# Two graph layers on one core: the key weights reloaded in two halves, the next h turned earlier, two quarter sums first, and the last pair's sums between results

## The chip, the cores and the metric

One core of a Trainium2 chip runs the whole program. The metric is the device time in microseconds (us) of one execution, as the median of several runs.

## The reference, cut to what matters

There are 64 graphs of 256 nodes with 512 features each, and two residual layers. The first is an attention weighted by the adjacency matrix, the second a mean over neighbours followed by one linear map. All of it is float32.

```python
h = relu(layernorm(x))                                  # x: (64, 256, 512)
q, k, v = h @ Wq.T + bq, h @ Wk.T + bk, h @ Wv.T + bv
weight = adj * exp(q @ k.T)                             # adj: (64, 256, 256)
x = x + (weight / weight.sum(-1)) @ v

g = relu(layernorm(x))
agg = (adj @ g) / max(adj.sum(-1), 1e-6)
x = x + relu(concat([g, agg], -1) @ W.T)                # W: (512, 1024)
```

## The kernel before, in words

**Tiles and rounds.** The graphs go in 32 pairs, a pair being four tiles of 128 nodes by 512 features. The loop is a software pipeline, written out by hand for each engine with semaphores. In round i TensorE does layer 0 of pair i up to the values, then layer 1 of pair j = i - 1, then the weighted sums of pair i. `first_step`, `step`, `last_step` and `final_step` are the start, the rounds, round 31 and the last pair's layer 1.

**Products.** Each float32 operand is split into a high part (ScalarE rounds it, `x_h`) and a low part (VectorE or GpSimd subtracts, `x_l`). A product is three matmuls, high by high, high by low and low by high, in lines 501 to 503. So every product needs a chain: a copy by ScalarE, then a subtraction by another engine, then TensorE.

**Order on TensorE in a round.** `kp` (keys times a matrix folded from Wq and Wk, kept in `n_h`, `n_l`), `v(0)`, the scores, `v(1..3)`, then seven products p0 to p6 of layer 1 with the aggregations `az` between them, then `sum_weights` and `av`. The seven products are a scheme of the Strassen kind: the left parts are A11, A12, A22 and the sums S1, S2, S3, S4 of quarters of g; p0 uses A11, p1 A12, p2 S1, p3 S2, p4 S3, p5 A22, p6 S4. S1 = quarter(1,0) + quarter(1,1), S3 = quarter(0,0) - quarter(1,0), S2 = S1 - quarter(0,0), S4 = quarter(0,1) - S2. VectorE makes the sums (`combine_s1` and so on, line 1157), ScalarE the high part (`high_part`, line 847), GpSimd the low part (`low_part`, line 394). The high and low parts of S1, S2, S3 and A22 lie in `hT_h`, `hT_l`, which layer 0 of pair i has read by then.

**One buffer for two sets of weights.** `n_h` and `n_l` (128 x 4 x 512 each) hold the key weights for `kp`, and between rounds the weights T1 (first half, for p2) and T2 (second half, for p3). `load_t` fetches T1 and T2 from `t_store` after `kp`; `load_n` fetches the key weights back from `n_store` after p3. `kp` of the next round waits for that (`n_loaded`).

**Turning h and g.** A transposed tile is made by VectorE in 32 x 32 blocks into `blocks` (`turn`, line 1053), stored to DRAM, and loaded back with the blocks exchanged into `turned`, once per half g of the pair (`store_blocks`, `load_turned`). `blocks` holds one half, so the second half is turned when the first is stored. `move_h` does it for the next pair's h, `move_g` for layer 1's g. From `turned`, ScalarE and GpSimd make `hT_h`, `hT_l` (`high_hT`, `low_hT`), which `kp` of the next round needs.

**Queues.** All transfers are issued by SyncE, in the written order. In a round: `load_x`, `move_g`, `load_t`, `move_h`, `load_n`, `store_out`, `load_adj`, `load_adjT`. A wait in this list holds back all that stands behind it.

**The round's end on VectorE.** `sum_ha0` and `layer1_result` (lines 1193, 1203, 1207) finish layer 1 after p6, `sum_inverses` and `finish_layer0` (line 1215) finish layer 0; line 1215 overwrites a tile of `x1` and so waits for its transfer to `out` (`out_stored`). The last pair (`final_step`) first waits for its adjacency matrix and sums its rows (`degrees`, line 1092), and then makes S1 to S4.

## Time and the profile before

| | |
|---|---|
| time, median of 3 runs | 2011.45 us (2009.27 to 2016.32) |
| the profiled execution: time, span | 2019.18 us, 2017.1 us |
| TensorE, matmul busy | 1919.7 us, 95% of the span |
| VectorE busy | 1601.1 us, 79% |
| ScalarE busy | 860.3 us, 43% |
| GpSimd busy | 1078.5 us, 53% |
| TensorE's mean granted clock | 0.986 of full |
| DMA | 370.69 MB, 184 GB/s over the span |

The profile is one execution, slower than the three timed ones by some 0.4%. The time holds 2.1 us beside the span. TensorE is busy almost throughout, so a change can gain what TensorE waits for, and what its clock loses. Which wait that is, and what ends last when it is taken away, has to be read from a round.

### The profile page before, as it was taken

What the parts mean: (1) busy time and instruction counts of PE and PEld (TensorE: products, weight loads), DVE (VectorE), ACT (ScalarE), POOL (GpSimd) and SP (SyncE); (2) the same over time, 40 slices, a digit from 0 to 9 for tenths busy, and PEclk for the clock granted to TensorE, in tenths of its full rate; (3) what the DMA queues carried; (4) which work ended last, traced back from release to release, by engine and by line L of the source; (5) the groups of instructions that cost most, each with busy time, mean ns of one, the idle gap of its engine ahead of it and who ended that gap; (6) DMA issues with size and microseconds to landing.
All of it is one profiled execution on the core that took longest, in us unless ns stands there. A gap on an engine that the chain in (4) does not pass through costs nothing.

```text
span 2017.1 us, 29172 instructions
## 1 busy us (share of the span) xinstructions
PE 1919.7 (95%) x8956; PEld 1584.5 (79%) x8956; DVE 1601.1 (79%) x2649; ACT 860.3 (43%) x1453; POOL 1078.5 (53%) x1066
## 2 busy tenths in 40 slices
PE   8899999999999999999999999999999999999996
PEld 5777887778877878878788787788778787887785
DVE  6888888787778788778877778877887877887865
ACT  4444444344443444443344443444444444443442
POOL 5655555465554565554555654655645655555542
PEclk9999999999999999999999999999999999999998
DMA  6455456555456455555554565554565554655531
GB/s 214 159 196 193 170 180 217 177 177 203 164 195 211 174 197 186 178 198 190 189 200 161 187 218 177 177 201 163 198 194 190 198 179 170 212 194 190 198 115 63
DMA packets 182241, 370.69 MB, mean 184 GB/s; under 512 B 16976, under 2 KB 114256, under 8 KB 166352
## 3 DMA queue, kind: packets, MB, share of 16 engines
q1 hardware_dynamic: 182224, 370.48, 54.1%
q8 instruction: 9, 0.15, 0.0%
q14 instruction: 8, 0.07, 0.0%
HBM read 266.60 MB, written 103.81 MB: 184 GB/s over the span
## 4 chain that ended last, share of the span: by engine, by line
DVE 23%; DMA 23%; PE 19%; POOL 15%; issue 9%; ACT 6%; SPq 4%; DVEq 1%; POOLq 0%; ACTq 0%
DMA turned_store<-blocks 10%; DMA n_l<-n_store 8%; PE bank L501 6%; PE bank L502 6%; PE bank L503 6%; DVE y L1157 6%; DMA out<-x 4%; POOL g_l L394 4%; POOL w_l L237 3%; SPq L259 3%; DVE blocks L1053 3%; POOL w L239 2%; POOL rs L373 2%; POOL hT_l L394 2%; ACT hT_h L847 2%
## 5 line engine op out<-in xcount | busy, mean ns | idle before, releaser
L389 POOL TENSOR_TENSOR hT_l<-turned,hT_h 128x512 fp32r<-128x512 f32 x122 | 171.8, 1429 | 303.7 <-ACT hT_h L807 303.7
L1053 DVE STREAM_TRANSPOSE blocks<-h 128x512 f32<-128x512 f32 x252 | 167.3, 693 | 171.6 <-DMA turned_store<-blocks 146.0
L501 PE MATMUL bank<-hT_h,n_h 128*128 128x512 f32 x512 | 210.9, 412 | 57.0 <-DMA n_l<-n_store 55.9
L237 POOL TENSOR_TENSOR w_l<-w,w_h 128x512 fp32r<-128x512 f32 x62 | 80.7, 1301 | 310.7 <-ACT w_h L840 310.7
L385 POOL TENSOR_TENSOR xb<-x_in,bv_b 128x512 f32<-128x512 f32 x128 | 165.4, 1295 | 77.7 <-DVE x L1215 73.4
L502 PE MATMUL bank<-hT_l,n_h 128*128 128x512 f32 x512 | 206.7, 404 | 0.0
L503 PE MATMUL bank<-hT_h,n_l 128*128 128x512 f32 x512 | 206.1, 403 | 0.0
L826 ACT ACTIVATE kz_h<-bank,kp_bias 128x512 fp32r<-128x512 f32 x128 | 86.7, 679 | 273.0 <-PE bank L503 271.4
L501 PE MATMUL bank<-wv_h,hT_h 128*128 128x512 f32 x512 | 199.7, 390 | 0.1
L502 PE MATMUL bank<-wv_l,hT_h 128*128 128x512 f32 x512 | 199.6, 390 | 0.0
L503 PE MATMUL bank<-wv_h,hT_l 128*128 128x512 f32 x512 | 199.2, 389 | 0.0
L501 PEld LDWEIGHTS bank<-hT_h,n_h 128*128 128x128 f32 x512 | 100.3, 196 | 90.5 <-DMA n_l<-n_store 65.6
L501 PE MATMUL bank<-mix_h,g_h 128*128 128x512 f32 x384 | 149.4, 389 | 0.0
L502 PE MATMUL bank<-mix_l,g_h 128*128 128x512 f32 x384 | 149.4, 389 | 0.0
L503 PE MATMUL bank<-mix_h,g_l 128*128 128x512 f32 x384 | 149.4, 389 | 0.0
L501 PE MATMUL bank<-hT_h,kz_h 128*128 128x256 f32 x512 | 144.9, 283 | 2.3 <-DVE kz_l L1138 2.3
L1207 DVE SCALAR_TENSOR_TENSOR x<-y,x 128x512 f32<-128x512 f32 x124 | 142.6, 1150 | 4.3
L503 PE MATMUL bank<-hT_h,kz_l 128*128 128x256 f32 x512 | 144.9, 283 | 0.0
L502 PE MATMUL bank<-hT_l,kz_h 128*128 128x256 f32 x512 | 144.9, 283 | 0.0
L807 ACT ACTIVATE hT_h<-turned 128x512 fp32r<-128x512 f32 x124 | 71.3, 624 | 143.4 <-DMA turned<-turned_store 143.2
L801 ACT ACTIVATE h<-x,rs 128x512 f32<-128x512 f32 x124 | 94.4, 809 | 87.2 <-POOL rs L379 87.2
L801 ACT ACTIVATE h<-x_in,rs 128x512 f32<-128x512 f32 x132 | 100.1, 806 | 65.8 <-POOL rs L379 65.5
(144 smaller groups left out, 5464.5 us busy)
## 6 DMA issues: line engine op xcount, KB each, us to landing
turned_store<-blocks SPq DMA_DIRECT2D x126, 512.0 KB, 3.4
turned<-turned_store SPq DMA_DIRECT2D x504, 128.0 KB, 2.8
x_in<-x SPq DMA_DIRECT2D x32, 1024.0 KB, 5.2
n_h<-t_store SPq DMA_DIRECT2D x31, 1024.0 KB, 5.8
n_l<-t_store SPq DMA_DIRECT2D x31, 1024.0 KB, 7.8
out<-x SPq DMA_DIRECT2D x124, 256.0 KB, 6.8
n_h<-n_store SPq DMA_DIRECT2D x30, 1024.0 KB, 6.6
n_l<-n_store SPq DMA_DIRECT2D x30, 1024.0 KB, 9.4
```

The source lines that it names most:

```text
L237: engine.tensor_tensor(w_l[:, g], w[:, g], w_h[:, g].bitcast(F32), ALU.subtract).then_inc(w_split, 1)
L385: pool.tensor_tensor(xb[:, t, :], x_in[:, t, :], bv_b[:, :], ALU.add).then_inc(xb_done, 1)
L389: pool.tensor_tensor(by_blocks(hT_l, t), turned_tile(t), by_blocks(hT_h, t).bitcast(F32), ALU.subtract).then_inc(hT_split, 1)
L394: pool.tensor_tensor(part_blocks(part_l[m]), part_source(m), part_blocks(part_h[m]).bitcast(F32), ALU.subtract).then_inc(part_split, 1)
L501: pe.matmul(dst, lh, rh, start=first, stop=False, skip_group_check=more)
L502: pe.matmul(dst, lh, rl, start=False, stop=False, skip_group_check=more)
L503: mm = pe.matmul(dst, ll, rh, start=False, stop=last, skip_group_check=more)
L801: nc.scalar.activation(h[:, t, :], src[:, t, :], ACT.Relu, bias=rs[n][:, 1, t:t + 1], scale=rs[n][:, 0, t:t + 1]).then_inc(h_done[n], 1)
L826: nc.scalar.activation(kz_h[:, dt, :], bank[KP_BANK[dt]][:, :], ACT.Identity, bias=kp_bias[:, dt:dt + 1]).then_inc(kp_high, 1)
L1053: nc.vector.transpose(blocks[:, :, :, t % NT, :].rearrange("p j c b -> p c j b"), h[:, t, :].rearrange("p (c j b) -> p c j b", c=DT, b=Q)) ...
L1157: nc.vector.tensor_tensor(dst, a, b, op).then_inc(combined, 1)
L1207: nc.vector.scalar_tensor_tensor(out=place[:, t, :], in0=y[:, :], scalar=0.0, in1=place[:, t, :], op0=ALU.max, op1=ALU.add).then_inc(x2_do ...
```

## The change

`load_n` is split in two: the first half of the key weights is fetched as soon as p2 has read T1, the second when p3 has read T2. Both stand in SyncE's list ahead of the second half of the next pair's h. VectorE turns the first half of that h right after S1 and S3, between two evictions of v, and the second half after S4. ScalarE and GpSimd make the parts of S1 and S3 ahead of other work (two tiles of `relu_norm` and the last eviction of v on ScalarE, `split_w` of the second graph on GpSimd). In the first step the low part of the weights' sum goes ahead of two mixes on GpSimd, and VectorE alternates `low_kp` with the next pair's statistics. For the last pair, its adjacency matrix is fetched into `blocks` early, and S1 to S4 are made between the results of the pair before, in a part of `xb`.

```diff
@@ SyncE
-            def load_n(j):
-                sp.wait_ge(p_psum, PER_PAIR * j + products_done(3, 1))
-                sp.dma_start(n_h[:, :, :].bitcast(F32), n_d[0]).then_inc(n_loaded, 16)
-                sp.dma_start(n_l[:, :, :].bitcast(F32), n_d[1]).then_inc(n_loaded, 16)
+            def load_n(j, p):
+                half = slice(2 * (p - 2), 2 * (p - 1))
+                sp.wait_ge(p_psum, PER_PAIR * j + products_done(p, 1))
+                sp.dma_start(n_h[:, half, :].bitcast(F32), n_d[0, :, half, :]).then_inc(n_loaded, 16)
+                sp.dma_start(n_l[:, half, :].bitcast(F32), n_d[1, :, half, :]).then_inc(n_loaded, 16)
...
                 load_t(i)
-                move_h(i + 1)
-                load_n(j)
+                store_blocks(0, 0, h_turned, T * i + NT, h_stored)
+                load_n(j, 2)
+                load_n(j, 3)
+                store_blocks(0, 1, h_turned, T * (i + 1), h_stored)
+                load_turned(0, 0, h_moved)
+                sp.wait_ge(h_stored[1], 16 * (i + 1))
+                load_turned(0, 1, h_moved)
                 store_out(j, x1)
...
                 move_g(i)
+                sp.dma_start(adj_last, adj_d[i]).then_inc(adj_loaded, 16)
                 store_out(j, x1)
-                load_adj(i)
@@ GpSimd: first_step, step
+                low_sum(0)
                 mix(wh_raw[1], wh_raw[1], wh_raw[0])
                 pool.wait_ge(mixed, 3)
                 mix(wz_raw[1], wz_raw[1], wh_raw[1])
-                low_sum(0)
-                low_mix(T2)
                 for t in range(NT):
                     low_hT(1, t)
+                low_mix(T2)
...
                 scale_and_shift(0, i + 1, 1)
+                low_part(j, S1)
+                low_part(j, S3)
                 split_w(pool, i, 1)
-                for m in (S1, S3, S2, A22, S4):
+                for m in (S2, A22, S4):
                     low_part(j, m)
@@ ScalarE: step
                 high_v(i, 2)
+                act.wait_ge(v_psum, T * (i + 1))
+                act.wait_ge(combined, 4 * j + 1)
+                high_part(j, S1)
+                act.wait_ge(combined, 4 * j + 2)
+                high_part(j, S3)
                 relu_norm(0, x_in, i + 1, 2)
                 relu_norm(0, x_in, i + 1, 3)
                 high_v(i, 3)
-                act.wait_ge(combined, 4 * j + 1)
-                high_part(j, S1)
                 act.wait_ge(sum_psum, i)
                 copy_p0(j, 0)
-                act.wait_ge(combined, 4 * j + 2)
-                high_part(j, S3)
                 copy_p0(j, 1)
@@ VectorE: step, last_step, final_step
                 combine_s3(j)
                 low_v(i, 2)
+                dve.wait_ge(g_stored[1], 16 * (j + 1))
+                turn_h(i + 1, 0)
                 low_v(i, 3)
                 combine_s2(j)
                 sum_z(j, 0)
                 sum_z(j, 1)
                 low_z(j, 0)
+                low_z(j, 1)
                 combine_s4(j)
-                low_z(j, 1)
-                dve.wait_ge(h_done[0], T * (i + 1) + NT)
-                dve.wait_ge(g_stored[1], 16 * (j + 1))
-                turn(0, h_turned)
-                dve.wait_ge(part_split, 7 * j + S4)
-                turn(1, h_turned)
+                dve.wait_ge(part_split, 7 * j + A22)
+                turn_h(i + 1, 1)
                 key_bias_of(i + 1, 0)
-                turn_h(i + 1, 1)
...
                 layer1_result(j, 1, LAST_AZ_BANK[1], x1)
+                combine_s1(i)
+                combine_s3(i)
                 layer1_result(j, 2, LAST_AZ_BANK[2], x1)
+                combine_s2(i)
                 layer1_result(j, 3, LAST_AZ_BANK[3], x1)
+                combine_s4(i)
...
                 degrees(j)
-                dve.wait_ge(x2_done, T * j)
-                combine_s1(j)
-                combine_s3(j)
-                combine_s2(j)
-                combine_s4(j)
                 sum_z(j, 0)
```

Line numbers in the rows of the changed program are its own (line 253 became 258, 1157 became 1177, 847 became 864, and so on).

**SyncE's list in a round**, from the store of the next h's first half on. Before:

```order
L253 DMA turned_store<-blocks 128x1024
L257 REGISTER_ALU
L259 DMA turned<-turned_store 32x4x256 x4
L252 REGISTER_ALU
L253 DMA turned_store<-blocks 128x1024
L259 DMA turned<-turned_store 32x4x256 x4
L284 ISA
L285 DMA n_h<-n_store 128x2048
L286 DMA n_l<-n_store 128x2048
```

The same place of the changed program:

```order
L258 DMA turned_store<-blocks 128x1024
L292 ISA
L293 DMA n_h<-n_store 128x1024
L294 DMA n_l<-n_store 128x1024
L292 REGISTER_ALU
L293 DMA n_h<-n_store 128x1024
L294 DMA n_l<-n_store 128x1024
L258 DMA turned_store<-blocks 128x1024
L263 DMA turned<-turned_store 32x4x256 x4
L351 REGISTER_ALU
L263 DMA turned<-turned_store 32x4x256 x4
```

The reload of the key weights moved ahead of the second store and of all eight loads of the next h, in four pieces of half the size.

**VectorE in a round, around S1, S3 and S2** (`y` holds S1 and then S2; bank0 and bank1 hold v(2) and v(3)). Before:

```order
L1157 TENSOR_TENSOR y<-turned 128x512
L1164 REGISTER_ALU
L1157 TENSOR_TENSOR turned<-turned 128x4x128
L1050 TENSOR_TENSOR v_l<-bank0,v_h 128x512
L1050 TENSOR_TENSOR v_l<-bank1,v_h 128x512
L1168 ISA
L1157 TENSOR_TENSOR y<-y,turned 128x512
```

The same place of the changed program:

```order
L1177 TENSOR_TENSOR y<-turned 128x512
L1184 REGISTER_ALU
L1177 TENSOR_TENSOR turned<-turned 128x4x128
L1070 TENSOR_TENSOR v_l<-bank0,v_h 128x512
L1073 STREAM_TRANSPOSE blocks<-h 128x4x4x32 x2
L1070 TENSOR_TENSOR v_l<-bank1,v_h 128x512
L1188 ISA
L1177 TENSOR_TENSOR y<-y,turned 128x512
```

Two transposes of the next h now stand ahead of S2 on VectorE. On ScalarE the last eviction of v, which `v_l<-bank1` waits for, moved behind the copies of S1 and S3.

**VectorE at the end**, from the third result of pair 30 to the first sum of pair 31's z. Before:

```order
L1203 SCALAR_TENSOR_TENSOR y<-bank7,deg_inv,w 128x512
L1207 SCALAR_TENSOR_TENSOR x1<-y,x1 128x512
L1203 SCALAR_TENSOR_TENSOR y<-bank3,deg_inv,w 128x512
L1207 SCALAR_TENSOR_TENSOR x1<-y,x1 128x512
L1092 TENSOR_REDUCE deg<-w 128x4
L1094 TENSOR_SCALAR deg<-deg 128x4
L1096 RECIPROCAL deg_inv<-deg 128x4
L1157 TENSOR_TENSOR y<-turned 128x512
L1157 TENSOR_TENSOR turned<-turned 128x4x128
L1157 TENSOR_TENSOR y<-y,turned 128x512
L1157 TENSOR_TENSOR y<-turned,y 128x512
L1178 TENSOR_TENSOR z_full<-bank5,z_full 128x512
```

The same place of the changed program:

```order
L1177 TENSOR_TENSOR xb<-turned 128x512
L1177 TENSOR_TENSOR turned<-turned 128x4x128
L1223 SCALAR_TENSOR_TENSOR y<-bank7,deg_inv,w 128x512
L1227 SCALAR_TENSOR_TENSOR x1<-y,x1 128x512
L1177 TENSOR_TENSOR xb<-xb,turned 128x512
L1223 SCALAR_TENSOR_TENSOR y<-bank3,deg_inv,w 128x512
L1227 SCALAR_TENSOR_TENSOR x1<-y,x1 128x512
L1177 TENSOR_TENSOR xb<-turned,xb 128x512
L1112 TENSOR_REDUCE deg<-blocks 128x4
L1114 TENSOR_SCALAR deg<-deg 128x4
L1116 RECIPROCAL deg_inv<-deg 128x4
L1198 TENSOR_TENSOR z_full<-bank5,z_full 128x512
```

The four sums moved from behind the degrees to between the results, and the degrees now stand behind S4.

## Rows read from the trace of the kernel before

**Rows 1.** Waits of TensorE: total us, times, longest.

```profile
PE bank L501 <- DMA n_l<-n_store: 55.9, 30, 3.0
PE bank L501 <- POOL hT_l L394: 15.0, 15, 7.8
...
PE bank L587 <- POOL sum_l L407: 3.2, 1, 3.2
...
PE bank L501 <- DMA n_l<-t_store: 2.0, 5, 0.6
...
PE bank L501 <- DVE v_l L1050: 1.6, 1, 1.6
```

**Rows 2.** TensorE's timeline: start, duration, instruction, [idle before <- releaser]; `kp` starts, first and last.

```profile
134.72 0.50 PE L501 MATMUL bank<-hT_h,n_h 128*128 128x512 f32 x1 [2.34 <-DMA n_l<-n_store]
...
1911.07 0.72 PE L501 MATMUL bank<-hT_h,n_h 128*128 128x512 f32 x1 [2.52 <-DMA n_l<-n_store]
```

**Rows 3.** Granted clock (third from the right), DMA share, GB/s around one `kp` start.

```profile
990.00:993.00 3.00, 0.13 (x1) 0.00 (x0) 1.44 (x1) 0.00 (x0) 0.89 (x1) 0.99 0.89 343
993.00:996.00 3.00, 2.83 (x7) 2.26 (x8) 2.05 (x4) 0.00 (x0) 1.16 (x1) 0.50 0.71 215
```

**Rows 4.** SyncE's timeline, one round: the issue of `n_l`.

```profile
1106.39 0.43 SPq L286 DMA_DIRECT2D n_l<-n_store  x1
```

**Rows 5.** TensorE, one round: p6's second half, `kp`, p3, p6's second half, `kp`.

```profile
1042.72 0.39 PE L501 MATMUL bank<-mix_h,g_h 128*128 128x512 f32 x1
...
1054.53 0.50 PE L501 MATMUL bank<-hT_h,n_h 128*128 128x512 f32 x1 [1.63 <-DMA n_l<-n_store]
...
1091.30 0.49 PE L501 MATMUL bank<-n_h,hT_h 128*128 128x512 f32 x1 [0.73 <-POOL hT_l L394]
...
1103.71 0.39 PE L501 MATMUL bank<-mix_h,g_h 128*128 128x512 f32 x1
...
1115.83 0.50 PE L501 MATMUL bank<-hT_h,n_h 128*128 128x512 f32 x1 [1.93 <-DMA n_l<-n_store]
```

**Rows 6.** VectorE, the same round: layer 0's result, S1, v(3), S2, two transposes.

```profile
1055.34 0.75 DVE L1215 SCALAR_TENSOR_TENSOR x<-bank,sum_inv,xb 128x512 f32<-128x512 f32 x1 [0.84 <-DMA out<-x]
...
1081.95 0.67 DVE L1157 TENSOR_TENSOR y<-turned 128x512 f32<-128x512 f32 x1
...
1085.48 0.69 DVE L1050 TENSOR_TENSOR v_l<-bank,v_h 128x512 fp32r<-128x512 f32 x1 [1.52 <-ACT v_h L796]
1087.38 1.77 DVE L1157 TENSOR_TENSOR y<-y,turned 128x512 f32<-128x512 f32 x1 [1.20 <-POOL hT_l L394]
...
1098.92 1.30 DVE L1053 STREAM_TRANSPOSE blocks<-h 128x512 f32<-128x512 f32 x2 [1.42 <-DMA turned_store<-blocks]
```

**Rows 7.** ScalarE, the same round: two tiles of the next h, S2's high part.

```profile
1083.44 1.52 ACT L801 ACTIVATE h<-x_in,rs 128x512 f32<-128x512 f32 x2 [1.83 <-POOL rs L379]
...
1089.17 0.63 ACT L847 ACTIVATE hT_h<-y 128x512 fp32r<-128x512 f32 x1 [1.72 <-DVE y L1157]
```

**Rows 8.** GpSimd, the same round: S2's low part, the next h's last two low parts.

```profile
1089.88 1.28 POOL L394 TENSOR_TENSOR hT_l<-y,hT_h 128x512 fp32r<-128x512 f32 x1 [1.29 <-ACT hT_h L847]
...
1110.15 3.00 POOL L389 TENSOR_TENSOR hT_l<-turned,hT_h 128x512 fp32r<-128x512 f32 x2 [3.75 <-ACT hT_h L807]
```

**Rows 9.** Issues on the DMA queue: KB each, median us to landing.

```profile
turned_store<-blocks SPq DMA_DIRECT2D x126, 512.0 KB, 3.4
...
out<-x SPq DMA_DIRECT2D x124, 256.0 KB, 6.8
...
n_l<-n_store SPq DMA_DIRECT2D x30, 1024.0 KB, 9.4
```

**Rows 10.** The last pair: its degrees on VectorE.

```profile
1980.83 1.22 DVE L1092 TENSOR_REDUCE deg<-w 128x4 f32<-128x1024 f32 x1 [4.32 <-DMA w<-adj]
```

**Rows 11.** The last pair on TensorE: p2 and the first `az`.

```profile
1985.12 0.79 PE L501 MATMUL bank<-n_h,hT_h 128*128 128x512 f32 x1 [7.76 <-POOL hT_l L394]
...
1995.38 0.47 PE L501 MATMUL bank<-kz_h,at_h 128*128 128x512 f32 x1 [2.45 <-DVE kz_l L1050]
```

More of the change, by code:

```diff
@@ L131, in gnn_layers @@
         turned = sb("turned", [P, G, P // Q, DT, NT, Q])
+        adj_last = blocks[:, :, :, :, :].rearrange("p j c t b -> p (j c t b)").rearrange("p (t n) -> p t n", n=nodes)
         turned_w = turned[:, :, :, :, :, :].rearrange("p g i c t b -> p (g i c t b)").rearrange("p (t o) -> p t o", o=dim)
@@ L224, in quarter, with is_last, staged, part_source @@
             return turned[:, g, :, 2 * k:2 * k + 2, :, :].rearrange("p i c t b -> p i (c t) b")
-        def staged():
-            return y[:, :].rearrange("p (i k b) -> p i k b", i=P // Q, b=Q)
-        def part_source(m):
-            return {A11: quarter(0, 0), A12: quarter(0, 1), A22: quarter(1, 1), S3: quarter(1, 0)}.get(m, staged())
+        def is_last(j):
+            return isinstance(j, int) and j == PAIRS - 1
+        def staged(j):
+            place = xb[:, 0, :] if is_last(j) else y[:, :]
+            return place.rearrange("p (i k b) -> p i k b", i=P // Q, b=Q)
+        def part_source(j, m):
+            return {A11: quarter(0, 0), A12: quarter(0, 1), A22: quarter(1, 1), S3: quarter(1, 0)}.get(m, staged(j))
         def part_blocks(part):
@@ L254, in store_blocks, with load_turned @@
                              blocks[:, :, :, :, :].rearrange("p j c t b -> p (j c t b)")).then_inc(stored[g], 16)
-            def load_turned(k, g, stored, count, moved):
-                sp.wait_ge(stored[g], 16 * count)
+            def load_turned(k, g, moved):
                 for jj in range(P // Q):
@@ L264, in move_h @@
                     store_blocks(0, g, h_turned, T * (i - 1) + NT * (g + 1), h_stored)
-                    load_turned(0, g, h_stored, i, h_moved)
+                    sp.wait_ge(h_stored[g], 16 * i)
+                    load_turned(0, g, h_moved)
             def move_g(j):
@@ L269, in move_g @@
                     store_blocks(1, g, g_turned, T * j + NT * (g + 1), g_stored)
-                    load_turned(1, g, g_stored, j + 1, g_moved)
+                    sp.wait_ge(g_stored[g], 16 * (j + 1))
+                    load_turned(1, g, g_moved)
             def store_t(k, done):
@@ L488, in final_step @@
                 low_part(j, A12)
+                for m in (S1, S3, S2, A22):
+                    low_part(j, m)
                 low_at(j)
-                for m in (S1, S3, S2, A22, S4):
-                    low_part(j, m)
+                low_part(j, S4)
             steps(pool, first_step, step, last_step, final_step)
@@ L551, in all_kp @@
                 if not is_first(i):
-                    pe.wait_ge(n_loaded, 32 * (i - 1))
+                    pe.wait_ge(n_loaded, 64 * (i - 1))
                 kp(i, 0)
@@ L874, in first_step @@
                 high_kp(0, 1)
+                high_kp(0, 2)
                 act.wait_ge(mixed, 1)
                 high_mix(T3)
-                high_kp(0, 2)
+                high_kp(0, 3)
                 act.wait_ge(key_bias_done, T)
@@ L880, in first_step @@
                 relu_norm(0, x_in, 1, 1)
-                high_kp(0, 3)
                 relu_norm(0, x_in, 1, 2)
@@ L894, in first_step @@
                 high_sum(0)
+                high_v(0, 2)
+                high_v(0, 3)
+                act.wait_ge(v_psum, T)
+                for t in range(NT):
+                    high_hT(1, t)
                 act.wait_ge(mixed, 3)
@@ L897, in first_step @@
                 high_mix(T2)
-                high_v(0, 2)
-                high_v(0, 3)
-                act.wait_ge(v_psum, T)
-                for t in range(T):
+                for t in range(NT, T):
                     high_hT(1, t)
@@ L1026, in final_step @@
                 high_part(j, S3)
+                act.wait_ge(adjT_loaded, 16 * (j + 1))
+                act.wait_ge(az_psum, T * j)
+                high_at(j)
                 act.wait_ge(combined, 4 * j + 3)
@@ L1037, in final_step @@
                 copy_u2(j, 1)
-                act.wait_ge(deg_done, 3 * j + 1)
+                act.wait_ge(y_done, T * j)
                 copy_u3(j, 0)
@@ L1160, in combine_s1 @@
                 dve.wait_ge(g_moved[1], 64 * (j + 1))
-                combine(staged(), quarter(1, 0), quarter(1, 1), ALU.add)
+                combine(staged(j), quarter(1, 0), quarter(1, 1), ALU.add)
             def combine_s3(j):
@@ L1168, in combine_s2 @@
                 dve.wait_ge(part_split, 7 * j + S1)
-                combine(staged(), staged(), quarter(0, 0), ALU.subtract)
+                combine(staged(j), staged(j), quarter(0, 0), ALU.subtract)
             def combine_s4(j):
                 dve.wait_ge(part_split, 7 * j + S2)
-                combine(staged(), quarter(0, 1), staged(), ALU.subtract)
+                combine(staged(j), quarter(0, 1), staged(j), ALU.subtract)
             def sum_z(j, r):
@@ L1251, in first_step @@
                     key_bias_of(0, t, ahead=False)
-                for g in range(G):
-                    layer0_stats(1, g)
-                for dt in range(DT):
-                    low_kp(0, dt)
+                low_kp(0, 0)
+                low_kp(0, 1)
+                layer0_stats(1, 0)
+                low_kp(0, 2)
+                layer0_stats(1, 1)
+                low_kp(0, 3)
                 turn_h(1, 0)
```

9 lines of the change are left out of this document (3 added, 6 removed).

## Prediction

> **What bounds the kernel now.** I read the waits of TensorE first, since it is busy for 95% of the span and every other engine for less. One wait stands out: 55.9 us in 30 waits, one in each round, of `kp` for the key weights' reload `n_l<-n_store`; the next, 15.0 us in 15 waits, is for a low part made by GpSimd, and half of that is one wait of 7.8 us [rows 1]. Then I read the timeline of `kp` starts: from the first shown to the last are 1776.35 us and 29 rounds, so 61.25 us a round [rows 2]. Last I took one round apart, the one from 1054.53 to 1115.83, which at 61.30 us is near the mean [rows 5].
>
> In that round TensorE waits 1.93 us for the reload and 0.73 us for S2 ahead of p3; the rest, 61.30 - 1.93 - 0.73 = 58.64 us, is its own work [rows 5]. That is the floor. Some waits cost more than their length: after 3 us in which TensorE worked for 0.13, the granted clock is 0.50 for the next 3 us, the lower of its two levels (1.2 instead of 2.4 GHz), which costs 1.5 us of work [rows 3].
>
> The reload is late because of its place on the queue, not its length alone: its `n_l` is issued at 1106.39, 15.1 us after p3 began, and lands 9.4 us later in the median, hence 24.5 us after p3's start [rows 4, 5, 9]. TensorE would be ready for `kp` at 1115.83 - 1.93 = 1113.90, 22.6 us after it.
>
> Now the point on which the forecast turns: a second loop is nearly as long as the round. From the end of p6's first half (1042.72) VectorE finishes layer 1 and layer 0, g is turned, moved and summed, and S1 begins at 1081.95: 39.23 us, of which 0.84 us is the wait of `x1` for its transfer to `out` [rows 5, 6]. From S1's start to the end of S2's low part (1089.88 + 1.28 = 1091.16) are 9.21 us [rows 6, 8]; p3 starts 0.14 us after that and ends, with its followers, p6's first half at 1103.71, 12.41 us later [rows 5]. Sum: 39.23 + 9.21 + 0.14 + 12.41 = 60.99 us against the measured 61.30. So if the reload's wait alone went, TensorE would wait for S2 ahead of p3 instead, and only what this loop gives up would be gained.
>
> **The change, part by part.**
>
> *Reload in two halves.* The same 2 MB in four transfers instead of two; two more issues of 0.43 us on SyncE [rows 4], which stands idle there. They are issued when p2 and p3 end, about 0.3 and 3 us after p3's start, instead of 15.1. At 215 to 343 GB/s, the rates shown [rows 3], 2 MB take 6 to 10 us, so they land by some 10 to 13 us after p3's start, with 9 us to spare before 22.6. The 55.9 us go as a wait of TensorE, from both sides: nothing of it is left, as long as SyncE isn't held ahead of it; it is held only by the first half of h being turned, which comes before p3.
>
> *The wait of `x1` for `out`.* The `out` transfers are issued behind the 2 MB today and take 6.8 us for 256 KB, where 512 KB of blocks take 3.4 [rows 9]. In the new order the reload has long landed. I take the 0.84 us as gone; the bounds are 0 and 0.84.
>
> *S1 to S2.* Counted from S1's start on VectorE: S1 and S3 take 0.67 us each, to 1.34; low v(2) 0.69, to 2.03; the two transposes that are put in here 1.30, to 3.33 [rows 6]. ScalarE copies S1 and then S3 (0.63 each [rows 7]), to about 2.0, makes two tiles of h in 1.52, to 3.5, and only then copies v(3), to 4.15 [rows 7]; VectorE's low v(3) follows to 4.9, and S2 stands behind it. So S2 no longer waits for S1's low part (which GpSimd now makes ahead of `split_w`, so by 0.67 + 0.63 + 1.28 = 2.6 at the earliest), but for v(3). S2 costs 0.67, as S1 does, or 1.77, as it does today beside GpSimd [rows 6]. GpSimd has S3's low part and the moved `split_w` to do just there, so I take 1.77, to 6.7; its copy 0.63 and low part 1.28 with two hand-overs of 0.05 make 8.7. Bounds: 7.5 with the short S2, 9.2 if nothing is won.
>
> The Trainium skill, SBUF — State Buffer, section Who interferes with whom, says that a VectorE instruction with two inputs in SBUF contends with a GpSimd instruction that reads SBUF, and that the pair of ports is held for the whole instruction. By that the long S2 is right and the new place of `split_w` works against the change: 8.7 us by the rule, 7.5 without. The trace agrees so far, with 0.67 us for S1 and 1.77 for S2 [rows 6].
>
> *After p3.* S4 now stands behind both low parts of z on VectorE, 0.69 us later; p4 needs copies that stand behind S4's on ScalarE. I cost that at nothing, because p3 and the `az` behind it run meanwhile, and at up to that 0.69 us a round if this cover is too short. The transposes of the second half come earlier, with no wait for a store (1.42 us today [rows 6]); VectorE has idle time there, so no gain.
>
> The loop is then 38.39 + 8.7 + 0.14 + 12.41 = 59.6 us. The round is the longer of 59.6 and 58.64. Thirty rounds gain 30 x (61.25 - 59.6) = 49.5 us; bounds 30 x 1.1 = 33 (S2 no earlier) and 30 x 2.6 = 78 (TensorE's floor). TensorE keeps a wait of about 1 us ahead of p3, where today's 0.73 us left no slow clock behind [rows 5].
>
> *The start.* `low_sum` ahead of two mixes takes the wait for `sum_l`, 3.2 us, and v's, 1.6 us, both behind GpSimd's mixes [rows 1]: 4.8 us, bounds 0 and 4.8.
>
> *The end.* The wait of 7.76 us ahead of p2 [rows 11] follows from VectorE's wait of 4.32 us for the adjacency matrix and the degrees and sums behind it [rows 10]; with the matrix fetched early and the sums made between the results, S1's parts are there when p1 ends. The clock's loss after it, 1.5 us as in [rows 3], goes with it. The degrees (1.22 us and two short ones) now stand between S4 and z's sums, so the wait of 2.45 us ahead of the first `az` [rows 11] grows by about 1.3. Net 8.0 us; bounds 6.5 (no clock) and 9.3 (no longer wait). The clock after the last `kp` start, whose first matmul takes 0.72 us against 0.50 [rows 2, 5], gives 1.5 more.
>
> Sum: 49.5 + 4.8 + 8.0 + 1.5 = 63.8 us. The profiled execution took 2019.18 us, 0.4% above the median of the three; taken from the median, 2011.45 - 63.8 = 1947.7 us.
>
> **The rivals.**
> - *TensorE's floor.* If S2 runs in 0.67 us, or g arrives sooner because h's low parts collide less with VectorE, the loop falls under 58.64. For it: S1 took 0.67 us in this round. Against it: GpSimd's queue at that place. Gain 78 + 14.3 = 92: 1919 us.
> - *S2 no earlier.* If v(3) comes later than I work out, the chain stays at 9.2 and the loop at 60.15: 33 + 14.3 = 47: 1964 us. For it: ScalarE waits 1.83 us today for those two tiles of h [rows 7]. Against: in the new order S1 and S3 fill that time.
> - *Nothing given back in the rounds.* The change then doesn't do in the rounds what it says: the wait only moves to p3, with the loop at 60.99 because `out` still lands late. Gain 8 + 14.3 = 22: 1989 us. Against it: `out` has an empty queue.
> - *Slower: the next h comes too late.* Its second half is stored and both halves are loaded behind 2 MB. Today its last low part is ready at 1110.15 + 3.00 = 1113.15, 21.9 us after p3's start [rows 5, 8], against the 22.6 at which `kp` could start. In the new order I get 10 to 13 (reload) + 3.4 (store [rows 9]) + 1.7 (four issues of 0.43 [rows 4]) and some 5 for landing, copies and low parts: 20 to 23. It makes the round as long as today's from 22.6 + 2.6 = 25.2 us on, and the whole kernel slower from about 25.7, the ends being worth 0.5 us a round; at 27 the time is 2011 + 39 = 2050 us.
>
> The Trainium skill, DMA: Bandwidth & Descriptors, section Queues, rings and completion order, says that SyncE's transfers share one ring on each DMA engine, and that descriptors are consumed in ring order. By that the store of h stands behind the whole reload, which is what this last rival needs; that `out` takes 6.8 us behind the reload agrees [rows 9].
>
> **How the numbers follow.** My forecast 0.43, TensorE's floor 0.20, S2 no earlier 0.22, nothing given back 0.08, the late h 0.07. The time is that of the forecast, 1948 us. The range from 1916 to 1980 takes in the floor and the unmoved S2 and leaves out the last two. A measurement of this kernel can tell 0.3% (6 us) from no change. All but the late h are faster by more; of the late h's 0.07 I give 0.02 to no change and 0.05 to slower.
>
> **What would show it.** In the changed profile the waits for `n_l<-n_store` are gone or under 2 us in all, those for `hT_l` come to 20 to 35 us at p3, the wait of line 1215's `x` for `out` is gone, `kp` starts lie 59.6 us apart, and 8.7 us pass from S1's start to S2's low part, with low v(3) just ahead of S2. `sum_l` and the adjacency matrix no longer hold anyone. It is wrong if `kp` waits for `hT_l` instead, if `kp` starts lie 58.7 or over 60.2 us apart, or if p2 waits for the other weights (2.0 us in 5 waits today [rows 1]) in most rounds, since less time now lies ahead of p2.

## The result, and the profile after

The changed kernel takes 1935.45 us (median of 8 runs, 1931.51 to 1936.86) against 2012.98 us for the kernel before on the same chip (2008.89 to 2016.32): ratio 0.9615, interval 0.9602 to 0.9628, or 77.5 us less. The forecast was 1948 us, 1916 to 1980. The time lies in the range, and the reload's wait went as forecast; but the loop that the forecast named as the new bound, 59.6 us a round, is 58.2 us long, and the rounds, 58.59 us, are shorter than even the 58.64 us that it called TensorE's floor.

The profiled execution took 1932.96 us, 86.2 less than that of before; each lies a little to one side of its median, hence not 77.5. TensorE's line in part 1 of the page (busy us, share of the span, instructions), first of before and then of after:

```profile
PE 1919.7 (95%) x8956; PEld 1584.5 (79%) x8956; DVE 1601.1 (79%) x2649; ACT 860.3 (43%) x1453; POOL 1078.5 (53%) x1066
```

```profile
PE 1893.2 (98%) x8956; PEld 1576.9 (82%) x8956; DVE 1579.5 (82%) x2649; ACT 861.6 (45%) x1453; POOL 1106.4 (57%) x1066
```

The same 8956 matmuls keep TensorE busy for 26.5 us less. The mean granted clock went from 0.986 to 0.994 of full; (1 - 0.986) x 2017.1 - (1 - 0.994) x 1930.9 = 16.7 us of it, as an estimate, are the lower clock, which in before stood at 10 of the 30 waits of `kp` for the reload, as in [rows 3]. The other 10 are not settled. TensorE's waits after (total us, times, longest), to be read against [rows 1]:

```profile
PE bank L518 <- DMA n_l<-t_store: 7.2, 11, 1.4
PE bank L518 <- DVE kz_l L1158: 6.5, 5, 5.1
PE bank L518 <- DVE kz_l L1070: 5.3, 1, 5.3
...
PE bank L518 <- DVE hT_l L1164: 2.8, 1, 2.8
...
PE bank L604 <- POOL sum_l L421: 0.7, 1, 0.7
```

The 55.9 us for the reload are gone, and so are the 15.0 us for GpSimd's `hT_l` at p2 and p3. The longest row is new in size: 7.2 us for the other weights, T1 and T2, at p2 (2.0 us before). Where the time came from shows in the starts of the third `kp` and the last, against [rows 2]:

```profile
134.43 0.39 PE L518 MATMUL bank<-hT_h,n_h 128*128 128x512 f32 x1
...
1833.57 0.39 PE L518 MATMUL bank<-hT_h,n_h 128*128 128x512 f32 x1
```

The 29 rounds between them take 1699.14 us, 58.59 each (61.25 before): 77.2 us. Up to the third `kp` 0.3 us are gained, and from the last `kp` to the end of the span 8.7 (1930.9 - 1833.57 = 97.33, before 2017.1 - 1911.07 = 106.03). Sum 86.2.

One round after, engine by engine (TensorE; VectorE's S1, low v(3), S2; GpSimd's `split_w` and S2's low part; SyncE's issues of the reload's `n_l`), against [rows 4 to 8]:

```profile
1177.58 0.39 PE L518 MATMUL bank<-mix_h,g_h 128*128 128x512 f32 x1
...
1223.31 0.48 PE L518 MATMUL bank<-n_h,hT_h 128*128 128x512 f32 x1
...
1235.69 0.39 PE L518 MATMUL bank<-mix_h,g_h 128*128 128x512 f32 x1
```

```profile
1215.36 0.68 DVE L1177 TENSOR_TENSOR y<-turned 128x512 f32<-128x512 f32 x1
...
1219.35 0.69 DVE L1070 TENSOR_TENSOR v_l<-bank,v_h 128x512 fp32r<-128x512 f32 x1 [0.78 <-ACT v_h L813]
1219.96 1.17 DVE L1177 TENSOR_TENSOR y<-y,turned 128x512 f32<-128x512 f32 x1
```

```profile
1219.29 1.29 POOL L242 TENSOR_TENSOR w_l<-w,w_h 128x512 fp32r<-128x512 f32 x1
...
1221.87 1.30 POOL L408 TENSOR_TENSOR hT_l<-y,hT_h 128x512 fp32r<-128x512 f32 x1
```

```profile
1223.87 0.43 SPq L294 DMA_DIRECT2D n_l<-n_store  x1
...
1226.72 0.44 SPq L294 DMA_DIRECT2D n_l<-n_store  x1
```

From p6's half (1177.58) to S1 are 37.78 us, to the end of S2's low part (1223.17) another 7.81, to p3 0.14, to the next p6 half 12.38: 58.11 us. Four such stretches, from one p6 half to the next, add up to the round whatever binds it. Whether the loop binds shows at p3 alone: here it stands directly behind p2 (12 matmuls from 1220.59), so TensorE lost nothing to S2. The reload's `n_l` halves are issued 0.6 and 3.4 us behind p3's start, not 15.1. The DMA queue (KB each, median us from issue to landing), against [rows 9]:

```profile
turned_store<-blocks SPq DMA_DIRECT2D x126, 512.0 KB, 4.3
...
n_l<-t_store SPq DMA_DIRECT2D x31, 1024.0 KB, 7.7
out<-x SPq DMA_DIRECT2D x124, 256.0 KB, 2.0
...
n_l<-n_store SPq DMA_DIRECT2D x60, 512.0 KB, 5.9
```

### The profile page after: what moved, and what is told of

The parts are those of the page before. It is cut to its first block, busy times and chain, and to the rows that moved or that the text cites. A ratio compares the mean times of both kernels' runs of the same rounds, so it can differ in the third digit from the quotient of the medians.

```text
span 1930.9 us, 29261 instructions
## 1 busy us (share of the span) xinstructions
PE 1893.2 (98%) x8956; PEld 1576.9 (82%) x8956; DVE 1579.5 (82%) x2649; ACT 861.6 (45%) x1453; POOL 1106.4 (57%) x1066
## 4 chain that ended last, share of the span: by engine, by line
PE 64%; DVE 14%; DMA 10%; issue 6%; SPq 2%; POOL 1%; ACT 1%; DVEq 0%; POOLq 0%; ACTq 0%
PE bank L518 22%; PE bank L520 21%; PE bank L519 21%; DMA turned_store<-blocks 5%; DMA n_l<-t_store 5%; DVE y L1223 2%; DVE x L1235 2%; SPq L263 2%; DVE stats L1091 2%; DVE x L1227 1%; DVE g_full L1213 1%; DVE deg L1112 1%; DVE mean_sum L1096 1%; DVE blocks L1073 1%; DVE sums L1252 1%
## 5 line engine op out<-in xcount | busy, mean ns | idle before, releaser
L403 POOL TENSOR_TENSOR hT_l<-turned,hT_h 128x512 fp32r<-128x512 f32 x122 | 183.0, 1527 | 258.9 <-ACT hT_h L824 258.5
L1073 DVE STREAM_TRANSPOSE blocks<-h 128x512 f32<-128x512 f32 x252 | 163.4, 686 | 111.8 <-DMA turned_store<-blocks 111.8
L518 PE MATMUL bank<-hT_h,n_h 128*128 128x512 f32 x512 | 200.2, 391 | 3.0 <-DVE hT_l L1164 2.8
L519 PE MATMUL bank<-hT_l,n_h 128*128 128x512 f32 x512 | 199.9, 390 | 0.0
L520 PE MATMUL bank<-hT_h,n_l 128*128 128x512 f32 x512 | 199.9, 390 | 0.0
L1227 DVE SCALAR_TENSOR_TENSOR x<-y,x 128x512 f32<-128x512 f32 x124 | 144.3, 1164 | 4.3
L1123 DVE CUSTOM_DVE_ANT_0 h<-h,u_b,bqk 128x512 f32<-128x512 f32 x128 | 121.6, 969 | 0.0
L387 POOL TENSOR_TENSOR rs<-var_eps,minus_half 128x2 f32<-128x2 f32 x128 | 90.0, 703 | 51.3 <-DVE var_eps L1101 45.1
```

Source lines behind the costliest of these rows:

```text
L387: pool.tensor_tensor(rs[n][:, 0, tiles], var_eps[n][:, tiles], minus_half[:, :], ALU.pow).then_inc(rstd_done[n], 1)
L403: pool.tensor_tensor(by_blocks(hT_l, t), turned_tile(t), by_blocks(hT_h, t).bitcast(F32), ALU.subtract).then_inc(hT_split, 1)
L518: pe.matmul(dst, lh, rh, start=first, stop=False, skip_group_check=more)
L519: pe.matmul(dst, lh, rl, start=False, stop=False, skip_group_check=more)
L520: mm = pe.matmul(dst, ll, rh, start=False, stop=last, skip_group_check=more)
L1073: nc.vector.transpose(blocks[:, :, :, t % NT, :].rearrange("p j c b -> p c j b"), h[:, t, :].rearrange("p (c j b) -> p c j b", c=DT, b=Q)) ...
```

## The experiments

Ratios are to the kernel before on the same chip in the same hours. A round is the mean of the 29 between the third and the last `kp`.

**1. The reload behind h again.** On SyncE, and its wait:

```
-                load_n(j, 2)
-                load_n(j, 3)
...
                 load_turned(0, 1, h_moved)
+                load_n(j)
```

> The changed kernel with one thing taken back: the key weights come in one piece and are queued behind the next h's transfers, as before. In the changed kernel's trace the last tile of h is turned at 1696.66 us of a round whose p3 starts at 1694.25 and whose next kp at about 1716.5. Its store would be issued there (it was issued at 1698.31, behind the reload), land 4.3 us later, the four loads take 1.7 us to issue, and the reload would go out near 1702.8 us and land 9.4 us later, at 1712.2, four us ahead of kp. If that holds, the reload's place on the queue no longer matters once h is turned early: rounds of 58.6 us, no wait for n_l at kp, 1935 us within 5. Rival: the place of the reload is what the change is worth: TensorE waits for n_l at kp in nearly every round again, rounds near 61 us, 1990 to 2010 us.

Measured: 0.9712 [0.9673, 0.9750], 1953.17 us, rounds of 59.06. TensorE's waits, and VectorE's group of adds `x<-y,x` (us in all, mean ns):

```profile
PE bank L515 <- DVE kz_l L1155: 17.1, 31, 5.6
PE bank L515 <- DMA n_l<-t_store: 6.6, 8, 1.7
```

```profile
L1224 DVE SCALAR_TENSOR_TENSOR x<-y,x 128x512 f32<-128x512 f32 x124 | 164.7, 1328 | 4.3
```

No wait for the reload came back, so the rival falls: once h is turned early, the reload's place on the queue no longer lets TensorE wait for it. In its old place it is issued 8.9 us behind p3's start in the median, not 15.1 as before, and lands at 18.1, where `kp` starts at 22.3. But 1935 us failed too. The scores now wait for the keys' low part in nearly every round; experiment 8 points to a reason.

**2. The reload alone.** The kernel before with the new `load_n` in two halves, and on SyncE (ahead of both of h's stores; in the changed kernel the first store stands ahead of the reload):

```
+                load_n(j, 2)
+                load_n(j, 3)
                 move_h(i + 1)
-                load_n(j)
```

> The kernel before with the reload alone changed: two halves, queued after p2 and p3 and ahead of both of h's stores; h is turned, and S1 and S3 are split, where they were. Theory of the prediction: the wait for n_l at kp goes, and the loop over p6, S1, S2 and p3 binds in its old order, in which S1's start to p3 takes 9.35 us (1081.95 to 1091.30 us) and not the 7.96 of the changed kernel: rounds near 60 us, 1970 to 1985 us, with waits of TensorE for S1 or S2. Rival one: the reload alone gives all, rounds of 58.6 us, about 1945 us with the old start and end. Rival two: h, turned late and stored behind the 2 MB of the reload, arrives after kp's place: TensorE waits for hT_l at kp, 2011 us or more.

Measured: 1.0327 [1.0287, 1.0368], 2076.76 us: 65 us slower than the kernel before, rounds of 63.28. The second rival was nearest, but not at its place: TensorE hardly waits for h at `kp`. Its largest waits, then in one round SyncE's store of h, VectorE's next transpose with the sum behind it, and p6:

```profile
PE bank L504 <- DVE w L1190: 61.6, 30, 3.0
PE bank L504 <- POOL hT_l L397: 20.2, 24, 7.8
```

```profile
1129.51 0.32 SPq L253 DMA_DIRECT2D turned_store<-blocks  x1
1136.40 1.74 SPq L259 DMA_DIRECT2D turned<-turned_store  x4
```

```profile
1136.47 1.30 DVE L1056 STREAM_TRANSPOSE blocks<-h 128x512 f32<-128x512 f32 x2 [5.69 <-DMA turned_store<-blocks]
1137.70 1.25 DVE L1190 TENSOR_TENSOR w<-bank,w 128x512 f32<-128x512 f32 x2
```

```profile
1138.50 0.69 PE L504 MATMUL bank<-mix_h,g_h 128*128 128x512 f32 x1 [2.67 <-DVE w L1190]
```

h's first store is issued behind the 2 MB and has landed 6.9 us later, when SyncE issues the load behind it. From its issue, this store takes 6.0 us to land in the median of the rounds, and 2.6 in the kernel before. VectorE must wait for that before it can turn the second half into the same `blocks`, and behind that transpose stands the sum that p6 needs. So the late h of the prediction's slower rival is real, but here it strikes through VectorE's order and not at `kp`. A reload ahead of both stores is a loss by itself. The changed kernel's own order, one store ahead of it, was not run in the kernel before; experiment 11 has that order without the early turn.

**3. S1 and S3 in their old place.** On ScalarE and, alike, on GpSimd (`split_w` first):

```
-                high_part(j, S1)
...
-                high_part(j, S3)
                 relu_norm(0, x_in, i + 1, 2)
                 relu_norm(0, x_in, i + 1, 3)
                 high_v(i, 3)
+                high_part(j, S1)
...
                 copy_p0(j, 0)
+                high_part(j, S3)
```

> The changed kernel with one thing taken back: ScalarE and GpSimd take S1 and S3 where they took them before (behind the relu of the last two tiles, high_v(3) and split_w(1)). Theory: S1 to p3 goes back from 7.96 us to about 9.35, the loop over p6, S1, S2 and p3 binds, and each of 30 rounds is 1.4 us longer: 1977 us (1965 to 1985), with TensorE waiting for S1 or S2's parts at p2 or p3. Rival: the loop has slack and TensorE's own work binds: 1935 us within 5.

Measured: 0.9738 [0.9697, 0.9778], 1959.02 us, rounds of 59.37; between theory and rival.

```profile
PE bank L516 <- DMA n_l<-t_store: 13.6, 14, 1.7
PE bank L516 <- POOL hT_l L408: 12.9, 22, 1.0
```

```profile
L1174 DVE TENSOR_TENSOR y<-y,turned 128x512 f32<-128x512 f32 x31 | 50.2, 1620 | 28.9 <-POOL hT_l L408 28.8
```

The waits of p3 for S2 are back. In 21 of 29 rounds p3 starts within 0.15 us of the end of S2's low part, and over all of them it starts 14.5 us later than its place behind p2: here the prediction's loop does bind. In the changed kernel it is 12 rounds and 1.4 us, no delay of them long enough to be listed as a wait. The order of S1 and S3 is worth 59.37 - 58.59 = 0.8 us a round, not 1.4. Of that, 0.45 us stand at p3; most of the rest stands ahead of p2, behind the T weights, and that wait varies between executions of one kernel (experiment 5).

**4. The reload in one piece,** issued at p3, still ahead of h's second store:

```
-                load_n(j, 2)
-                load_n(j, 3)
+                load_n(j)
```

> The changed kernel with the reload in one piece, issued when p3 is done and still ahead of h's second store. Theory: the first half goes 2.7 us later, but all of it lands at about p3's start + 3.3 + 9.4 = 12.7 us, 9.6 us ahead of the next kp at + 22.3, so nothing waits for it: 1935 us within 5. Rival: 2 MB together in front of h's second store make h late: its last low part comes at + 16 to 21.75 us now, and from 1 us later on TensorE waits for hT_l at kp in part of the rounds: 1940 to 1965 us.

Measured: 0.9719 [0.9682, 0.9755], 1956.66 us, rounds of 59.53. The size is the rival's, its mechanism isn't there (the only wait for `hT_l` at `kp` from the third on is one of 0.6 us): the waits are for the keys' low part and the T weights.

```profile
PE bank L515 <- DVE kz_l L1155: 22.0, 27, 3.6
PE bank L515 <- DMA n_l<-t_store: 14.3, 19, 1.4
```

In the round whose `kp` starts at 1087.59, VectorE's last add `x<-y,x`, and GpSimd's `at_l` beside it:

```profile
1086.99 2.94 DVE L1224 SCALAR_TENSOR_TENSOR x<-y,x 128x512 f32<-128x512 f32 x1
```

```profile
1086.98 2.40 POOL L423 TENSOR_TENSOR at_l<-adjT,at_h 128x1024 fp32r<-128x1024 f32 x1
```

The add starts 0.01 us behind `at_l` and ends 0.55 behind its end (1089.93 against 1089.38).

**5. The changed kernel again,** as the base for the next three.

> The changed kernel once more, unaltered, as the base for the kernels beside it: 1935.5 us within 3, rounds of 58.6 us.

Measured: 0.9619 [0.9592, 0.9645], the same ratio as above; 1944.5 us, as this chip also took 2021.68 for the kernel before. Rounds of 58.98, and 17 waits for the T weights, 17.8 us in all: these vary between executions.

**6. The old order in the last two steps.** On VectorE, with the copies, low parts and the load that belong to it:

```
-                combine_s1(i)
-                combine_s3(i)
                 layer1_result(j, 2, LAST_AZ_BANK[2], x1)
-                combine_s2(i)
                 layer1_result(j, 3, LAST_AZ_BANK[3], x1)
-                combine_s4(i)
...
                 degrees(j)
+                dve.wait_ge(x2_done, T * j)
+                combine_s1(j)
...
```

> The changed kernel with its last two steps taken back to the order before: the last pair's sums and degrees are made behind all results, its S parts come from y, and the last adjacency load waits for the output stores. Theory: the last pair's end, 97.33 us from its kp to the end of the span, goes back to before's 106.03, and the wait of 7.8 us at p2 in the last step returns while the 5.3 us for z's low part goes to 2.5: 1944 us (1941 to 1948). Rival: the last pair is bound elsewhere and the reordering only moved the wait: 1935 to 1938 us.

Measured: 0.9652 [0.9627, 0.9678], 0.0033 or 6.7 us above its base; the intervals touch. The two waits are the theory's:

```profile
PE bank L517 <- POOL hT_l L408: 8.0, 1, 8.0
...
PE bank L517 <- DVE kz_l L1069: 2.2, 1, 2.2
```

From the last `kp` to the end are 1945.4 - 1842.88 = 102.5 us, 5.2 more than the changed kernel's 97.33: a wait of 8.0 saved, one of 2.2 made 5.3. The other 3.5 of the 8.7 us don't belong to this reordering.

**7. T1 and T2 in two halves.** On SyncE and TensorE:

```
-                sp.dma_start(n_h[:, :, :].bitcast(F32), t_d[0]).then_inc(t_loaded, 16)
-                sp.dma_start(n_l[:, :, :].bitcast(F32), t_d[1]).then_inc(t_loaded, 16)
+                for k in range(2):
+                    half = slice(2 * k, 2 * k + 2)
+                    sp.dma_start(n_h[:, half, :].bitcast(F32), t_d[0, :, half, :]).then_inc(t_loaded[k], 16)
+                    sp.dma_start(n_l[:, half, :].bitcast(F32), t_d[1, :, half, :]).then_inc(t_loaded[k], 16)
...
-                pe.wait_ge(t_loaded, 32 * i)
+                pe.wait_ge(t_loaded[0], 32 * i)
...
                 strassen(j, 2, 1)
+                pe.wait_ge(t_loaded[1], 32 * i)
```

> The changed kernel with the T1 and T2 weights (2 MB) loaded in two halves as well, p2 waiting for the first half alone and p3 for the second. Theory: TensorE's 11 waits for that load, 7.2 us in all, go, and nothing else stands within a few tenths behind them: 1929 us (1926 to 1932). Rival: S1's low part or the clock takes their place, since the loop over p6, S1, S2 and p3 takes as long: 1935 us within 3.

Measured: 0.9522 [0.9500, 0.9544], 1922.31 us, 22.2 below its base. The 17.8 us are gone and nothing takes their place:

```profile
PE bank L520 <- DVE kz_l L1162: 6.0, 2, 5.1
...
PE bank L520 <- DMA n_l<-t_store: 0.7, 1, 0.7
```

Rounds are 58.16 us, with 57.96 as the shortest and commonest: that is TensorE's own round. What held the changed kernel above it is mostly the T load. In one round, its `n_l`'s issue and p2:

```profile
1682.23 0.43 SPq L287 DMA_DIRECT2D n_l<-t_store  x1
```

```profile
1691.71 0.49 PE L518 MATMUL bank<-n_h,hT_h 128*128 128x512 f32 x1 [1.38 <-DMA n_l<-t_store]
```

It goes out behind the loads of g, some 25 us after `kp`, takes 7.7 us in the median, and p2's place is 33.0 us after `kp`: there is no slack, and p2 needs only half of it.

**8. One piece, without `at_l`.** Experiment 4's kernel with part of the computation left out (as its expectation says):

```
-                low_at(i)
+                low_at(i, cut=True)
```

> The kernel with the reload in one piece, with one part of the computation left out: from the second pair on, the low part of the adjacency (GpSimd's at_l, 128x1024, 2.4 us ahead of kp) is made over 8 of 256 columns only. In the one-piece kernel's trace the add x<-y,x of VectorE that starts 0.60 us ahead of a kp takes 2.94 us and ends 0.55 us behind that at_l, where the same add takes 0.69 elsewhere; everything to the keys' low part then comes late and TensorE waits 22.0 us in 27 rounds for kz_l. Theory: the two engines get in each other's way there, so without at_l the adds are short, the waits for kz_l go, and the time falls from 1956 to 1936 us (1930 to 1942). Rival: the keys' low part is late for another reason (the transfers): 1956 us within 5.

Measured: 0.9517 [0.9491, 0.9544], 1921.85 us, 0.0202 or 41 us below experiment 4 and 20 below the changed kernel.

```profile
PE bank L516 <- DVE kz_l L1156: 4.0, 1, 4.0
...
PE bank L516 <- DMA n_l<-t_store: 1.6, 2, 0.8
```

```profile
L1225 DVE SCALAR_TENSOR_TENSOR x<-y,x 128x512 f32<-128x512 f32 x124 | 107.1, 864 | 4.3
```

The adds take 864 ns in the mean and not 1326 (experiment 4; 1164 in the changed kernel), both waits are gone, T's too, and most rounds are 57.96 us. So the theory holds, and the gain is larger than the 1930 to 1942 us that it allowed. The adds stand ahead of layer 0's result, its norm, the keys' low part and g; g's transfers stand ahead of the T load. By this, one GpSimd instruction beside them makes scores and p2 late together. In experiment 4 the order on the queue shifted `at_l` onto the adds; in experiment 1 they are as long in the mean (1328 ns), but that `at_l` is the cause there too was not tried. Since the cut also lets the adjacency's next load go earlier, a share of that is not excluded.

**9 and 10. The end and the start once more,** both on top of experiment 7's halves. First the degrees behind z's low parts, then also `low_at(0)` behind `begin(1)` on GpSimd:

```
-                degrees(j)
                 sum_z(j, 0)
...
                 low_z(j, 1)
+                degrees(j)
```

```
                 low_mix(T2)
-                low_at(0)
...
                 begin(i)
                 if is_first(i):
+                    low_at(0)
```

> The changed kernel with T1 and T2 loaded in two halves (as in the run before this one that did that alone: 0.9522 of the kernel before) and, in the last step, the degrees made behind z's low parts in place of ahead of them. Theory: TensorE's last wait of 5.3 us for z's low part shrinks by the 1.6 us of the three degree instructions that no longer lie ahead of it: 0.9514 (0.9500 to 0.9530). Rival: the wait stays, since the sums of z wait for p1 and not for VectorE: 0.9522.

> The kernel of the run ahead of this one with one thing more: in the first step GpSimd makes the adjacency's low part (2.40 us at 74.71) behind its four adds to xb and the two scalings of the new h, not ahead of them. Theory: those scalings, which release ScalarE's relu at 80.92, come some 3 us earlier, and TensorE's wait of 5.1 us for kz_l in the scores at 86.31 shrinks to about 2: 3 us less than the run ahead, ratio 0.0015 lower. Rival: the relu waits for VectorE's moments (77.3 us) and little is gained, or the adjacency's transposed load, which that low part releases, comes too late for the weighing: same time or 1 to 5 us more.

Measured: 0.9531 [0.9517, 0.9545] and 0.9527 [0.9510, 0.9543]; 1921.15 and 1921.53 us. Neither can be told from experiment 7. In 9 the last wait for z's low part shrank as expected, from 5.31 to 3.64 us, which is less than the runs can tell:

```profile
1897.69 0.47 PE L520 MATMUL bank<-kz_h,at_h 128*128 128x512 f32 x1 [3.64 <-DVE kz_l L1074]
```

In 10 the wait in the first scores went, and the rival took it back: the first store of g holds VectorE, since SyncE waits for the moved `at_l` ahead of it in its list, and TensorE waits further on.

```profile
83.71 0.35 PE L520 MATMUL bank<-hT_h,kz_h 128*128 128x256 f32 x1 [0.30 <-DVE kz_l L1162]
...
100.08 0.79 PE L520 MATMUL bank<-wv_h,hT_h 128*128 128x512 f32 x1 [4.91 <-ACT w L853]
```

```profile
93.95 0.71 DVE L1077 STREAM_TRANSPOSE blocks<-h 128x512 f32<-128x512 f32 x1 [9.73 <-DMA turned_store<-blocks]
```

**11. The turn back.** The changed kernel with h's first half turned behind S4:

```
                 low_v(i, 2)
-                dve.wait_ge(g_stored[1], 16 * (j + 1))
-                turn_h(i + 1, 0)
...
                 combine_s4(j)
+                dve.wait_ge(g_stored[1], 16 * (j + 1))
+                turn_h(i + 1, 0)
                 dve.wait_ge(part_split, 7 * j + A22)
```

> The changed kernel with one thing taken back: the next h's first half is turned behind S4 and not between the last two low parts of v; the order on the queue stays (h's first store, the reload's halves, h's second store). Theory: h's first store goes out at about 1696.7 us of the round of p3 at 1694.4 and not at 1688.1, VectorE then waits for its landing some 4.3 us, till about 1701, ahead of the second half's turn and of the sums for p6, the second store goes about 4 us later, and h's last low part comes about 4 us later than at + 16 to 21.75 us from p3: TensorE waits for hT_l at kp or for ha1 at p6, 2 to 4 us a round: 1995 to 2055 us. Rival: there is slack, and only the collisions of GpSimd and VectorE near kp move: 1935 to 1960 us.

Measured: 0.9939 [0.9923, 0.9956], 2001.72 us, rounds of 60.74: 65 us above the changed kernel, as the theory had it. `kp` waits again, now for h:

```profile
PE bank L518 <- POOL hT_l L403: 47.5, 29, 2.3
```

No wait for the reload came back. Without the two transposes in VectorE's gap, 12 of the change's 77 us are left.

**12. The first step as before** (the three engines' `first_step` of the kernel before).

> The changed kernel with the first step's order of before on ScalarE, VectorE and GpSimd. By the prediction the new first step is worth 4.8 us: 1940 us. By the two profiles, in which the third kp starts at 134.72 us before and at 134.43 us in the changed kernel, it is worth 0.3 us of the 2.0 that the missing wait for the reload alone should have given there: 1934 to 1936 us, or 1 to 2 us better than the changed kernel.

Measured: 0.9640 [0.9626, 0.9653], 1943.38 us, 4 to 5 us above the changed kernel's ratios by the medians, with intervals that touch. Its third `kp` comes 106.58 us after its first, against 106.16 and 106.91 in the changed kernel's two profiles. The 4 us are the forecast's size, but no profile shows them at the start. Open.

## Why the prediction was right, and where it was wrong

- **The reload's wait** (55.9 us gone): it went as forecast. The reason given, the reload's place on the queue, is only a part: with h turned early the wait is gone in the old place too (experiment 1), and the halves and the new place are worth some 20 us through other waits. The early turn, which the prediction took only as the cover that lets SyncE reach the reload, carries 65 of the 77 us, since without it `kp` waits for h (experiment 11). The prediction had the late h as a rival and did not say that the early turn keeps it away.
- **`x1`'s wait for `out`**: right; `out` lands in 2.0 us, not 6.8, and that wait is no longer among VectorE's.
- **"The loop is then 59.6 us. The round is the longer of 59.6 and 58.64"**: this step failed, in the size of its terms and in what it took for evidence. Over 28 rounds the stretches have means of 37.92 (38.39 taken), 7.83 (8.7 taken), 0.14 as the hand-over where p3 does wait for S2, and 12.3 us: 58.2. The first of them runs from 37.2 to 38.8 us, so this is a mean and no bound. That the four stretches of before gave 60.99 was no evidence of a loop, since they add up to the round in any case. The evidence is p3: it starts within 0.15 us of S2's low part in 18 of 29 rounds of before, in 21 of experiment 3 and in 12 of the changed kernel, and is late by 9.6, 14.5 and 1.4 us in all. So the mechanism is real and binds in experiment 3; in the changed kernel it costs next to nothing. Why S1 comes 0.47 us sooner after p6 than was taken, no run shows.
- **S1 to S2, 8.7 us**: mis-sized by 0.9. S2 takes 1.17 us, neither 0.67 nor the 1.77 that I chose, since it starts when 0.62 us of `split_w` are left and ends 0.55 us behind it. The length depends on how far the GpSimd instruction has come, not on which of two values applies. That agrees with the Trainium skill (SBUF — State Buffer, Who interferes with whom), by which a VectorE instruction with two inputs in SBUF contends with a GpSimd instruction that reads SBUF, over a pair of ports that is an exclusive lock.
- **TensorE's floor, 58.64 us**: too high by 0.68. It was one round of before less its two listed waits, and what a wait costs beside its listed length stayed in it. Matmuls start every 0.23 us but their rows are 0.39 long, and a wait counts from the end of the row ahead, so each leaves out 0.16 us; the rest is slower work right behind. Against a round of 57.96 us in experiment 7, the 0.68 us lie in the groups of matmuls beside the waits of p3 and `kp`; the others agree within 0.01 us.
- **What binds in its place**: the T load at p2. The prediction named it as a sign of being wrong and gave it no price. It costs 7.2 us in 11 listed waits in one execution and 17.8 in 17 in another, and experiment 7 takes it away. Counted from the start of one group of matmuls to the next, the 29 rounds of before lie 95 us above 29 x 57.96: 77 at `kp`, 14 in p2 and p3, 4 ahead of p2. Those of the changed kernel lie 18 above: 9 ahead of p2, 5.5 in p2 and p3, 3.5 at the scores. So the reload's wait, with the slow work behind it, cost 77 us, where [rows 1] list 55.9. With the T load out of the way the rounds are near TensorE's floor. That 1922 us is near the 1919 of the prediction's rival by that name is in part chance: its floor was 0.68 us a round too high, its start 4.5 us too good.
- **Signs**: `kp` starts lie 58.59 us apart, under the 58.7 that it called wrong, and the 20 to 35 us of waits for `hT_l` at p3 never came.
- **The start, 4.8 us**: by the profile 0.3, although the wait of 2.34 us for the reload at the third `kp` [rows 2] went too. v no longer holds TensorE and `sum_l` only for 0.7 us, but the second `kp` now waits 2.8 us for `hT_l` and the scores behind it 5.1 for `kz_l`.
- **The end, 8.0 us**: 5.2 by experiment 6. The wait for S1's parts went as forecast; the one for z's low part grew by 3, not by 1.3. Of the other 3.5 us, 2.1 lie between the last `kp` and the p2 behind it (41.02 us before, 38.92 after), where before had the lower clock behind its wait at `kp`; 1.5 were forecast for that.

```profile
1908.85 0.76 PE L518 MATMUL bank<-kz_h,at_h 128*128 128x512 f32 x1 [5.31 <-DVE kz_l L1070]
```

- **The sum**: rounds 77.2 us where 49.5 were forecast, start 0.3 for 4.8, end 8.7 for 8.0 + 1.5. So 86.2 between the two profiled executions, and 77.5 between the medians, where 63.8 were forecast. The rounds' term was too small by 28 us, and the start's, too large by 4.5, hid little of it. The time lies inside the range because the range took in the rival of TensorE's floor; by what binds in the rounds it is TensorE's floor that came true, with the T load on top, and that the forecast's number is the nearer one is luck.

## What to carry to other kernels

Moving a bulk load forward on a shared queue can be paid by a small store that is then issued behind it: look for the engine that waits for that store to land, and what stands behind it in that engine's order. A floor taken from one round less its listed waits still holds the time just ahead of those waits and the slow work behind them; take it from the shortest round, or from a stretch without waits. Stretches that run from an event to the same event a round later always add up to the round: a loop binds only where a hand-over is tight, and that has to be counted over the rounds. When two loops come within half a microsecond of each other, price the third in line too, since that is what will be left.

## What the runs showed of the hardware

VectorE's add `x<-y,x` and z's low part `kz_l<-z_full,kz_h`, of 128x512 with both inputs in SBUF, take 0.69 us alone. When one of them, or S2, starts while a GpSimd instruction of over 1 us runs and has 0.18 us or more left, it ends 0.54 to 0.56 us behind that one's end: so in all 175 such cases of the changed kernel's trace, with 0.18 to 1.27 us left. That is sharper than "they contend", and it lets a collision be computed from two rows.

When the two start together, some 0.01 us decides which one pays. In two rounds of the changed kernel the add starts 0.01 us ahead of `at_l`, takes its 0.69, and `at_l` takes 2.94 us; in five others the add's lead is under 0.01 us, and it is the add that ends 0.55 us behind `at_l`, whose 2.40 stay as they are. In each pair the rows are VectorE's and GpSimd's:

```profile
484.22 0.69 DVE L1227 SCALAR_TENSOR_TENSOR x<-y,x 128x512 f32<-128x512 f32 x1
...
484.23 2.94 POOL L426 TENSOR_TENSOR at_l<-adjT,at_h 128x1024 fp32r<-128x1024 f32 x1
...
1773.74 2.94 DVE L1227 SCALAR_TENSOR_TENSOR x<-y,x 128x512 f32<-128x512 f32 x1
...
1773.75 2.39 POOL L426 TENSOR_TENSOR at_l<-adjT,at_h 128x1024 fp32r<-128x1024 f32 x1
```
